# Tiles of x scaled one at a time by two engines, a load held until x arrives, a residual in halves

## The chip, the cores and the metric

The kernel runs on all 8 cores of one Trainium2 chip. Each core has TensorE (PE, matrix products and transposes into PSUM), VectorE (DVE), ScalarE (ACT), GpSimd (POOL) and SyncE (SP, which here only issues DMAs). The engines run their own instruction streams and meet by semaphores. The metric is the device time of the slowest core, in microseconds.

## The reference

A transformer block on x of shape (4, 1024, 128): an attention whose weights come from a small network, then a mixture of 16 experts of which 8 are taken per token, and a shared expert.

```
def attn(x, W1, b1_, W2, b2_):          # x is layernorm(x)
    h = jnp.tanh(jnp.einsum('btd,ed->bte', x, W1) + b1_)
    s = jnp.einsum('bte,oe->bto', h, W2) + b2_
    e = jnp.exp(s - jnp.max(s, axis=1, keepdims=True))
    return jnp.cumsum(e * x, axis=1) / jnp.cumsum(e, axis=1)

def ffn(x, gate_w, w_gate, w_up, w_down, sw_gate, sw_up, sw_down):   # x is layernorm(x)
    scores = jax.nn.sigmoid(_l2norm(xf) @ _l2norm(gate_w).T)
    topk_scores, topk_idx = jax.lax.top_k(scores, 8)
    combine = one_hot(topk_idx) weighted by topk_scores / sum(topk_scores)
    y = einsum(silu(xf @ w_gate[e]) * (xf @ w_up[e]), w_down[e])      # for each expert e
    return sum_e combine[e] * y[e] + silu(xf @ sw_gate) * (xf @ sw_up) @ sw_down

x = x + attn(_layernorm(x), ...)
x = x + ffn(_layernorm(x), ...)
```

## The kernel before, in words

Two cores share a sequence of 1024 tokens. Each loads all of it as eight tiles of 128 tokens, two tiles to a piece (pieces 0 to 3), and gives out the 512 tokens of its own half, tiles 4 to 7. Every engine's stream is written out by hand, so the order in the code is the order in its queue.

First stage. SP loads pieces 0 and 2 of x (L198), W1 (L199), the gate and up weights of the experts in two loads (L201, L202), the down weights (L203) and a selection matrix (L205). ACT's queue loads pieces 1 and 3 (L214) and two small tensors. For each piece DVE takes the statistics (`spread1`, L384), adds epsilon (`plus_eps1`, L389, tile `var_eps`), POOL raises to the power -1/2 (L327, tile `rstd`), and DVE makes a bias for ACT (`shift`, L394). The scaled tile is `xn`: ACT makes tiles 0 to 3 (`scaled`, L222, which needs the shift), DVE makes tiles 4 to 7 (L419, which needs only the mean and POOL's result). PE turns two tiles of a piece (`turn_xn`, L641) into PSUM; ACT copies pieces 0 and 2 out (`turned`, L227), DVE pieces 1 and 3 (L425), to `xnt`. PE multiplies by W1 (`hidden`, L646), ACT takes tanh (`hidden_of`, L231) and PE the product with -w2 (`score`, L652). A product of fp32 operands with a 256 or 64 wide result is two instructions in the profile for each call; a transpose is one.

While PE does this DVE goes on to the router's weights (L434 to L438) and then to two casts of the first half of the gate and up weights (`gu_hi`, L442), which wait for the first of the two loads. Only after them, in its queue, comes `low_row` (L446), the smallest score of each row. From it follow the maximum over all tokens, the weights exp(s - max), prefix sums, and the attention result plus x, `att` (L490), for the core's own four tiles.

Second stage. DVE normalizes `att` to `xf` in two pieces (L504), PE turns each (`turn_xf`, L721), ACT and DVE split it into a high and a low part (`xft_hi`, L272; `xft_lo`, L521), and PE starts the experts' products (L736, L737, L740). The residual, that is `att` itself, is put into the PSUM banks of the result by products with the identity (L714), between `turn_num` and `turn_xf`.

In places PE runs products of constants whose results nobody reads (`keep_warm`, L630), in the numbers given by the WARM constants: 14 at the start, one (`WARM_COPY`) behind the turn of piece 0, seven (`WARM_ATT`) ahead of the residual and one (`WARM_NORM`) behind it.

Of the kernel before, what the change touches and what calls it, by code (L numbers as in the profile page):

```python
# [10 lines left out]
TILES = OWN // P  # L11
# [14 lines left out]
NORM_EPS = 1e-12  # L26

WARM_COPY = 1
WARM_START, WARM_TOP, WARM_WEIGHT, WARM_DEN, WARM_NUM, WARM_ATT, WARM_NORM = 14, 2, 4, 2, 1, 7, 1  # L30

C_W1, C_COLUMNS, C_ALL = P, 3 * P, 3 * P + 4
# [3 lines left out]
def attention_moe_kernel(nc: bass.Bass, x, small, gate_w, pair_select, gate_up, down_w, out):  # L37
# [8 lines left out]
    with ctx:  # L46
# [141 lines left out]
        def tile(t):  # L188
            return slice(t * P, (t + 1) * P)
# [5 lines left out]
        @block.sync  # L195
        def _(sp):
            for k in range(0, PIECES, 2):
                sp.dma_start(xin[:, tiles_of(k), :].rearrange("p t d -> p (t d)"), x[k]).then_inc(x_loaded[k], 16)  # L198
            sp.dma_start(w1t[:], small[:, C_W1:C_W1 + P]).then_inc(s["w1_in"], 16)  # L199
            half = PAIRS * CHUNK_W // 2  # L200
            sp.dma_start(gu[:, 0:half], gate_up[:, 0:half]).then_inc(s["gu_in_a"], 16)  # L201
            sp.dma_start(gu[:, half:GU], gate_up[:, half:GU]).then_inc(s["gu_in_b"], 16)  # L202
            sp.dma_start(dn[:], down_w).then_inc(s["dn_in"], 16)  # L203
            sp.wait_ge(s["select_zero"], 1)
            sp.dma_start(select_f[0:2 * E, :], pair_select).then_inc(s["select_in"], 16)  # L205
            sp.wait_ge(s["result_dve"], 1)
            sp.dma_start(out[:, piece(1)], result_t[:, piece(1)]).then_inc(s["stored"], 16)
            sp.wait_ge(s["stored"], 32)

        @block.scalar  # L210
        def _(act):
# [7 lines left out]

            def scaled(t):
                return nc.scalar.activation(xn[:, t, :], xin[:, t, :], ACT.Identity, bias=shift1[:, t:t + 1],  # L222
                                            scale=rstd1[:, t:t + 1])

            def turned(k):
                act.wait_ge(s["xnt_ps"], k + 1)
# [2 lines left out]
            def hidden_of(k):  # L229
                act.wait_ge(s["hid_ps"], k + 1)  # L230
                nc.scalar.activation(hid[:, piece(k)], ps_hid[k][:, 0:PW], ACT.Tanh,  # L231
                                     bias=b1_col).then_inc(s["hid_set"], 1)

            act.wait_ge(s["shift1_set"], 1)
            scaled(0)
            scaled(1).then_inc(s["xn_act"], 1)
            act.wait_ge(s["shift1_set"], 2)
            scaled(2)
            turned(0)
            scaled(3).then_inc(s["xn_act"], 1)  # L240
            act.wait_ge(s["columns_in"], 16)
            nc.scalar.activation(neg_w2[:], w2_col, ACT.Identity, scale=-1.0).then_inc(s["negated"], 1)
            hidden_of(0)
            turned(2)
            hidden_of(1)
            hidden_of(2)
            hidden_of(3)

# [127 lines left out]
        def _(dve):  # L376
# [25 lines left out]
            def plus_eps1(k):  # L402
                plus_eps(bn1, var_eps1, k, "spread1_set", "stats1_set")

            spread1(0)
            plus_eps1(0)
            spread1(1)
            plus_eps1(1)
            shift(0)
            spread1(2)  # L410
            shift(1)
            plus_eps1(2)
            spread1(3)
            plus_eps1(3)

            def scaled(k):
                dve.wait_ge(s["rstd1_set"], k + 1)
                for t in piece_tiles(k):
                    last = nc.vector.tensor_scalar(xn[:, t, :], xin[:, t, :], bn1[:, t, MEAN:MEAN + 1], rstd1[:, t:t + 1],  # L419
                                                   ALU.subtract, ALU.mult)  # L420
                last.then_inc(s["xn_dve"], 1)

            def turned(k):
                dve.wait_ge(s["xnt_ps"], k + 1)
                nc.vector.tensor_copy(xnt[:, piece(k)], ps_xnt[k][:, 0:PW]).then_inc(s["xnt_dve"], 1)  # L425

            scaled(2)
            turned(1)
            scaled(3)
            turned(3)  # L430

            dve.wait_ge(s["gate_w_in"], 16)
            nc.vector.tensor_tensor(gw_sq[:], gw[:], gw[:], ALU.mult).then_inc(s["gw_dve"], 1)  # L434
# [189 lines left out]
        def _(pe):  # L624
# [8 lines left out]
            keep_warm(WARM_START, 7)  # L633

            def turn_xn(k):
                if k < 2:
                    pe.wait_ge(s["xn_act"], k + 1)
                else:
                    pe.wait_ge(s["xn_dve"], k - 1)
                for t in piece_tiles(k):  # L640
                    last = nc.tensor.transpose(ps_xnt[k][:, tile(t - k * PIECE_TILES)], xn[:, t, :], ident[:])  # L641
                last.then_inc(s["xnt_ps"], 1)

            def hidden(k):
                pe.wait_ge(s["xnt_dve" if k % 2 else "xnt_act"], k // 2 + 1)
                mm(ps_hid[k][:, 0:PW], w1t[:], xnt[:, piece(k)], start=True, stop=True).then_inc(s["hid_ps"], 1)  # L646

# [6 lines left out]

            pe.wait_ge(s["ident_set"], 1)
            turn_xn(0)
            keep_warm(WARM_COPY, 7)
            pe.wait_ge(s["w1_in"], 16)
            hidden(0)  # L660
            turn_xn(1)
            turn_xn(2)
            hidden(1)
            turn_xn(3)
            hidden(2)

            pe.wait_ge(s["negated"], 1)
            score(0)
            hidden(3)
            score(1)  # L670
            score(2)
            score(3).then_inc(s["score_ps"], 1)
            keep_warm(WARM_TOP, 4)
# [32 lines left out]
            mm(ps_top[:, 0:E], gw[:], gw_diag[:], start=True, stop=True).then_inc(s["gwt_ps"], 1)  # L706
            keep_warm(WARM_NUM, 0)
            turn_num(1)
            keep_warm(WARM_ATT, 4)

            pe.wait_ge(s["inv_den_set"], 1)
            pe.wait_ge(s["att_set"], TILES)
            for t in range(TILES):
                mm(ps_y[t // PIECE_TILES][:, tile(t % PIECE_TILES)], att[:, t, :], ident[:],  # L714
                   start=t % PIECE_TILES == 0, stop=False)
            keep_warm(WARM_NORM, 4)

            def turn_xf(p):
# [190 lines left out]
```

## Time and profile before

| | before |
|---|---|
| time, median of 3 runs | 48.21 us (48.17 to 48.52) |
| profiled execution | 47.79 us |
| its span, slowest core (core 3) | 45.9 us |
| spans of the eight cores | 45.3 to 45.9 us |
| PE busy | 41.0 us (89% of the span) |
| VectorE busy | 29.6 us (64%) |
| GpSimd busy | 27.4 us (60%) |
| ScalarE busy | 23.2 us (51%) |
| read from HBM | 2.44 MB |

The span goes from the first to the last instruction of the slowest core; the profiled execution's own time is 1.9 us longer. All times in rows are microseconds from the start of that core's span, and core 3 is meant where no core is named. PEld is PE's loading of weights, which runs beside its products. "Busy" is a mean over stages with different limits, so it doesn't say what bounds a stage; the chain that ended last and the waits ahead of an instruction do.

### The profile page before, as it was taken

The page shows a single profiled execution, that of the slowest core. Times are in us where ns is not written, and L with a number is a line of the kernel's source. Part 1 is how long each engine was busy: PE and PEld are TensorE (multiplying, and loading weights), DVE is VectorE, ACT ScalarE, POOL GpSimd, SP SyncE. Part 2 cuts the span into 40 slices and gives each one's busy share as a digit, 9 for nine tenths or more (in the row PEclk, how much of TensorE's full clock was granted, in tenths as well). Part 3 has the DMA queues.
Part 4 walks back from the last instruction along what each step waited for, and adds up shares of the span by engine and source line. Part 5 has one row for each costly group of instructions (what it writes and reads, how often), then busy time and mean ns, then how long its engine had stood idle before and what let it go on. Part 6 is the DMA issues. An engine that isn't in the chain of part 4 may idle for free.

```text
span 45.9 us, 737 instructions; the slowest of 8 cores (45.3 to 45.9 us)
## 1 busy us (share of the span) xinstructions
PE 41.0 (89%) x232; PEld 30.8 (67%) x232; DVE 29.6 (64%) x101; ACT 23.2 (51%) x46; POOL 27.4 (60%) x36
## 2 busy tenths in 40 slices
PE   0999997799998899997999999999999999999700
PEld 0333343479855767595999878868898889899500
DVE  2206675559247899988537999899960975297210
ACT  0066197745508999504208759459812939414300
POOL 4950967002910899560670059999999999992000
PEclk9999999999999999999999999999999999999999
DMA  0098699999300000000000000000000000000042
GB/s 0 21 348 126 110 214 228 272 329 366 99 11 0 0 0 0 7 0 0 14 0 0 0 0 0 0 0 0 0 0 0 0 0 0 14 0 0 0 148 80
DMA packets 1667, 2.74 MB, mean 60 GB/s; under 512 B 336, under 2 KB 1248, under 8 KB 1664
## 3 DMA queue, kind: packets, MB, share of 16 engines
q1 hardware_dynamic: 1056, 2.29, 18.2%
q10 hardware_dynamic: 608, 0.40, 2.8%
q8 instruction: 2, 0.03, 0.3%
q14 instruction: 1, 0.01, 0.1%
HBM read 2.44 MB, written 0.26 MB: 59 GB/s over the span
## 4 chain that ended last, share of the span: by engine, by line
PE 77%; DVE 11%; issue 2%; POOL 2%; ACT 1%
PE bank L630 13%; PE bank L736 9%; PE bank L740 9%; PE bank L737 9%; PE bank L646 5%; PE bank L809 5%; PE bank L783 4%; PE bank L805 4%; PE bank L806 4%; PE bank L652 4%; PE bank L682 3%; DVE att L490 2%; DVE bn L384 2%; POOL rstd L350 2%; PE bank L641 2%
## 5 line engine op out<-in xcount | busy, mean ns | idle before, releaser
L630 PE MATMUL bank<-warm 128*128 128x512 bf16 x32 | 10.7, 472 | 1.1 <-DVE warm L378 1.1
L372 POOL TENSOR_TENSOR h_lo<-hfull,h_hi 128x512 fp32r<-128x512 f32 x7 | 8.8, 1292 | 0.1
L338 POOL TENSOR_TENSOR gu_lo<-gu,gu_hi 128x256 fp32r<-128x256 f32 (+1 forms) x9 | 6.1, 703 | 2.3 <-DVE xw L456 2.3
L736 PE MATMUL bank<-xft_hi,gu_hi 128*128 128x512 f32 (+1 forms) x20 | 7.4, 373 | 0.0
L630 PEld LDWEIGHTS bank<-warm 128*128 128x128 bf16 x32 | 3.7, 121 | 5.3 <-issue 3.3
L737 PE MATMUL bank<-xft_hi,gu_lo 128*128 128x512 f32 (+1 forms) x20 | 7.1, 360 | 0.0
L740 PE MATMUL bank<-xft_lo,gu_hi 128*128 128x512 f32 (+1 forms) x20 | 7.0, 366 | 0.0
L276 ACT ACTIVATE silu<-bank 128x512 f32<-128x512 f32 x8 | 4.7, 594 | 3.1 <-PE bank L740 3.0
L553 DVE TENSOR_TENSOR hfull<-prod,bank 128x512 f32<-128x512 f32 x7 | 4.7, 683 | 2.2 <-PE bank L783 2.2
L280 ACT CAST h_hi<-hfull 128x512 fp32r<-128x512 f32 x7 | 4.2, 618 | 2.0 <-DVE hfull L553 1.9
L548 DVE TENSOR_TENSOR prod<-silu,bank 128x512 f32<-128x512 f32 x7 | 4.8, 684 | 0.1
L360 POOL TENSOR_TENSOR dn_lo<-dn,dn_hi 128x640 fp32r<-128x640 f32 (+1 forms) x2 | 2.8, 1434 | 3.1 <-DVE comb_hl L593 3.1
L805 PE MATMUL bank<-h_hi,dn_hi 128*128 128x256 f32 x16 | 4.2, 280 | 0.0
L806 PE MATMUL bank<-h_hi,dn_lo 128*128 128x256 f32 x16 | 4.2, 279 | 0.0
L737 PEld LDWEIGHTS bank<-xft_hi,gu_lo 128*128 128x128 f32 x20 | 3.8, 189 | 0.5
L740 PEld LDWEIGHTS bank<-xft_lo,gu_hi 128*128 128x128 f32 x20 | 3.6, 188 | 0.6
L736 PEld LDWEIGHTS bank<-xft_hi,gu_hi 128*128 128x128 f32 x20 | 3.8, 188 | 0.4
L327 POOL TENSOR_TENSOR rstd<-var_eps,minus_half 128x2 f32<-128x2 f32 x4 | 2.7, 702 | 2.0 <-DVE var_eps L389 2.0
L809 PE MATMUL bank<-h_lo,dn_hi 128*128 128x256 f32 x16 | 3.6, 287 | 0.0
L384 DVE BATCH_NORM_STATS2 bn<-xin 128x6 f32<-128x256 f32 x4 | 1.7, 426 | 2.3 <-DMA xin<-x 2.3
L646 PE MATMUL bank<-xnt,w1t 128*128 128x256 f32 x8 | 2.6, 409 | 0.6 <-ACT xnt L227 0.3
L806 PEld LDWEIGHTS bank<-h_hi,dn_lo 128*128 128x128 f32 x16 | 3.0, 188 | 0.1
(122 smaller groups left out, 79.1 us busy)
## 6 DMA issues: line engine op xcount, KB each, us to landing
gu<-gate_up SPq DMA_DIRECT2D x1, 576.0 KB, 9.1
dn<-down_w SPq DMA_DIRECT2D x1, 576.0 KB, 10.4
gu<-gate_up SPq DMA_DIRECT2D x1, 512.0 KB, 7.9
xin<-x ACTq DMA_DIRECT2D x2, 128.0 KB, 3.7
xin<-x SPq DMA_DIRECT2D x2, 128.0 KB, 3.3
select_f<-pair_select SPq DMA_DIRECT2D x1, 128.0 KB, 10.1
out_t<-result_t ACTq DMA_DIRECT2D x1, 128.0 KB, 1.8
out_t<-result_t SPq DMA_DIRECT2D x1, 128.0 KB, 1.7
```

The source lines that it names most:

```text
L276: nc.scalar.activation(silu[c][:], ps_gate[c % 2][:], ACT.Silu).then_inc(s["silu_set"], 1)
L338: nc.gpsimd.tensor_tensor(gu_lo[:, cols], gu[:, cols], word(gu_hi[:, cols]), ALU.subtract).then_inc(s["gu_lo_set"], 1)
L372: nc.gpsimd.tensor_tensor(h_lo[c][:], hfull[c][:], word(h_hi[c][:]), ALU.subtract).then_inc(s["h_lo_pool"], 1)
L548: nc.vector.tensor_tensor(prod[c][:], silu[c][:], ps_up[c % 2][:], ALU.mult).then_inc(s["prod_set"], 1)
L630: mm(bank[free][:], warm[:], warm[:].unsqueeze(1).broadcast_to([P, TILES, P]), start=True, stop=True)
L646: mm(ps_hid[k][:, 0:PW], w1t[:], xnt[:, piece(k)], start=True, stop=True).then_inc(s["hid_ps"], 1)
L736: mm(out_[:, tokens], gu_hi[:, cols], xft_hi[:, tokens], start=True, stop=False)
L737: mm(out_[:, tokens], gu_lo[:, cols], xft_hi[:, tokens], start=False, stop=False)
L740: return mm(out_[:, tokens], gu_hi[:, first:first + P], xft_lo[:, tokens], start=False, stop=True)
L805: mm(ps_y[p][:, 0:PW], dn_hi[:, cols], h_hi[c][:, piece(p)], start=False, stop=False)
L806: mm(ps_y[p][:, 0:PW], dn_lo[:, cols], h_hi[c][:, piece(p)], start=False, stop=False)
L809: return mm(ps_y[p][:, 0:PW], dn_hi[:, c * D:(c + 1) * D], h_lo[c][:, piece(p)], start=False, stop=c == LAST)
```

## The change

Six edits, none of which changes what is computed.

1. Tiles of `xn` are divided anew. ACT makes tiles 1 and 5 (`XN_ACT`), DVE makes 0, 2, 3, 4, 6 and 7 (`XN_DVE`). Each tile is signalled by itself, and `turn_xn` waits tile by tile where it waited for a piece.
2. DVE's queue in the first stage is written in a new order. The statistics of piece 2 stand ahead of shift(0), shifts 1 and 3 are gone (shift(2) is new), and the tiles' scalings stand between the statistics.
3. Piece 3 of `xnt` is copied by ACT and no more by DVE.
4. PE turns piece 1 right behind piece 0, ahead of hidden(0), and the warm-up product there is gone. Hidden(2) and hidden(3) each stand behind a score.
5. SP waits for x's first piece ahead of the first gate/up load.
6. The residual is added in two halves, each when its two tiles of `att` are there, with two warm-up products ahead of each half and two behind. Before, there were seven ahead of all of it and one behind.

```diff
-WARM_COPY = 1
-WARM_START, WARM_TOP, WARM_WEIGHT, WARM_DEN, WARM_NUM, WARM_ATT, WARM_NORM = 14, 2, 4, 2, 1, 7, 1
+
+XN_ACT, XN_DVE = (1, 5), (0, 2, 3, 4, 6, 7)
+WARM_START, WARM_TOP, WARM_WEIGHT, WARM_DEN, WARM_NUM, WARM_ATT, WARM_NORM = 14, 2, 4, 2, 1, 2, 2
...
+            sp.wait_ge(x_loaded[0], 16)
             sp.dma_start(gu[:, 0:half], gate_up[:, 0:half]).then_inc(s["gu_in_a"], 16)
...
             def scaled(t):
-                return nc.scalar.activation(xn[:, t, :], xin[:, t, :], ACT.Identity, bias=shift1[:, t:t + 1],
-                                            scale=rstd1[:, t:t + 1])
+                act.wait_ge(s["shift1_set"], 1 if t < TILES else 2)
+                nc.scalar.activation(xn[:, t, :], xin[:, t, :], ACT.Identity, bias=shift1[:, t:t + 1],
+                                     scale=rstd1[:, t:t + 1]).then_inc(s["xn_act"], 1)
...
-            act.wait_ge(s["shift1_set"], 1)
-            scaled(0)
-            scaled(1).then_inc(s["xn_act"], 1)
-            act.wait_ge(s["shift1_set"], 2)
-            scaled(2)
+            scaled(1)
             turned(0)
-            scaled(3).then_inc(s["xn_act"], 1)
+            scaled(5)
             act.wait_ge(s["columns_in"], 16)
             nc.scalar.activation(neg_w2[:], w2_col, ACT.Identity, scale=-1.0).then_inc(s["negated"], 1)
             hidden_of(0)
             turned(2)
             hidden_of(1)
+            turned(3)
             hidden_of(2)
             hidden_of(3)
...
+            def scaled(t):
+                dve.wait_ge(s["rstd1_set"], t // PIECE_TILES + 1)
+                nc.vector.tensor_scalar(xn[:, t, :], xin[:, t, :], bn1[:, t, MEAN:MEAN + 1], rstd1[:, t:t + 1],
+                                        ALU.subtract, ALU.mult).then_inc(s["xn_dve"], 1)
...
             def turn_xn(k):
-                if k < 2:
-                    pe.wait_ge(s["xn_act"], k + 1)
-                else:
-                    pe.wait_ge(s["xn_dve"], k - 1)
                 for t in piece_tiles(k):
+                    pe.wait_ge(s["xn_act" if t in XN_ACT else "xn_dve"],
+                               XN_ACT.index(t) + 1 if t in XN_ACT else XN_DVE.index(t) + 1)
                     last = nc.tensor.transpose(ps_xnt[k][:, tile(t - k * PIECE_TILES)], xn[:, t, :], ident[:])
                 last.then_inc(s["xnt_ps"], 1)
...
+            def residual(p):
+                pe.wait_ge(s["att_set"], PIECE_TILES * (p + 1))
+                for t in piece_tiles(p):
+                    mm(ps_y[p][:, tile(t - p * PIECE_TILES)], att[:, t, :], ident[:], start=t % PIECE_TILES == 0,
+                       stop=False)
+
+            pe.wait_ge(s["inv_den_set"], 1)
             keep_warm(WARM_ATT, 4)
-
-            pe.wait_ge(s["inv_den_set"], 1)
-            pe.wait_ge(s["att_set"], TILES)
-            for t in range(TILES):
-                mm(ps_y[t // PIECE_TILES][:, tile(t % PIECE_TILES)], att[:, t, :], ident[:],
-                   start=t % PIECE_TILES == 0, stop=False)
+            residual(0)
+            keep_warm(WARM_ATT, 4)
+            residual(1)
             keep_warm(WARM_NORM, 4)
```

DVE's queue in the first stage, from the statistics of piece 1 (the first row) to the router's weights (`gw_sq`): `bn` are statistics, `xn` a scaling, `xnt` a copy out of PSUM. Before is marked -, the change +.

```order
 L384 BN_STATS bn<-xin 128x6
 L389 TENSOR_SCALAR var_eps<-bn 128x2
-L394 SCALAR_TENSOR_TENSOR shift<-bn,rstd 128x2
 L384 BN_STATS bn<-xin 128x6
 L394 SCALAR_TENSOR_TENSOR shift<-bn,rstd 128x2
+L407 TENSOR_SCALAR xn<-xin,bn,rstd 128x128
 L389 TENSOR_SCALAR var_eps<-bn 128x2
+L407 TENSOR_SCALAR xn<-xin,bn,rstd 128x128 x2
 L384 BN_STATS bn<-xin 128x6
 L389 TENSOR_SCALAR var_eps<-bn 128x2
```

The first shift moved behind the statistics of piece 2, and three tiles' scalings (0, 2 and 3) came in ahead of the statistics of piece 3.

PE's queue from the warm-up at the start to the last score, before and then with the change: `xn` in a row's inputs is a transpose, `xnt` the hidden product and `hid` the scores, one row's count being of tiles.

```order
L630 MATMUL bank<-warm 128x512 x14
L641 MATMUL bank<-ident,xn 128x128 x2
L630 MATMUL bank<-warm 128x512
L646 MATMUL bank<-xnt,w1t 128x256
L641 MATMUL bank<-ident,xn 128x128 x4
L646 MATMUL bank<-xnt,w1t 128x256
L641 MATMUL bank<-ident,xn 128x128 x2
L646 MATMUL bank<-xnt,w1t 128x256
L652 MATMUL bank<-neg_w,hid 128x64 x2
L646 MATMUL bank<-xnt,w1t 128x256
L652 MATMUL bank<-neg_w,hid 128x64 x6
```

With the change the same stretch reads as follows.

```order
L630 MATMUL bank<-warm 128x512 x14
L639 MATMUL bank<-ident,xn 128x128 x4
L647 MATMUL bank<-xnt,w1t 128x256
L639 MATMUL bank<-ident,xn 128x128 x2
L647 MATMUL bank<-xnt,w1t 128x256
L639 MATMUL bank<-ident,xn 128x128 x2
L653 MATMUL bank<-neg_w,hid 128x64 x2
L647 MATMUL bank<-xnt,w1t 128x256
L653 MATMUL bank<-neg_w,hid 128x64 x2
L647 MATMUL bank<-xnt,w1t 128x256
L653 MATMUL bank<-neg_w,hid 128x64 x4
```

Piece 1's transposes moved ahead of the first hidden product, the single warm-up went, and the third hidden product moved from ahead of the first scores to behind them.

## Rows read from the trace of the kernel before

**Rows 1.** The page's chain that ended last: shares of the span by engine.
```profile
PE 77%; DVE 11%; issue 2%; POOL 2%; ACT 1%
```

**Rows 2.** The chain in order of time: start us, us, what.
```profile
1.13 5.67 PE bank L630 x14
...
21.18 0.44 PE bank L721 x2
```

**Rows 3.** Timeline, DVE: start us, us, engine line op out<-in xcount [idle before <-releaser].
```profile
3.82 0.43 DVE L384 BATCH_NORM_STATS2 bn<-xin 128x6 f32<-128x256 f32 x1 [2.33 <-DMA xin<-x]
...
6.02 0.16 DVE L394 SCALAR_TENSOR_TENSOR shift<-bn,rstd 128x2 f32<-128x2 f32 x1 [0.17 <-POOL rstd L327]
6.10 0.16 DVE L389 TENSOR_SCALAR var_eps<-bn 128x2 f32<-128x2 f32 x1
...
8.50 0.42 DVE L425 COPY xnt<-bank 128x256 f32<-128x256 f32 x1 [0.83 <-PE bank L641]
...
10.99 0.74 DVE L442 CAST gu_hi<-gu 128x512 fp32r<-128x512 f32 x2
12.56 0.17 DVE L446 TENSOR_REDUCE low_row<-bank 128x1 f32<-128x8 f32 x1 [0.83 <-PE bank L652]
```

**Rows 4.** Timeline, POOL, the powers of the first normalization.
```profile
4.61 1.38 POOL L327 TENSOR_TENSOR rstd<-var_eps,minus_half 128x2 f32<-128x2 f32 x2 [1.66 <-DVE var_eps L389]
6.34 1.37 POOL L327 TENSOR_TENSOR rstd<-var_eps,minus_half 128x2 f32<-128x2 f32 x2 [0.35 <-DVE var_eps L389]
```

**Rows 5.** Timeline, ACT.
```profile
5.55 1.26 ACT L222 ACTIVATE xn<-xin,shift,rstd 128x128 f32<-128x128 f32 x3 [1.40 <-DVE shift L394]
7.06 0.37 ACT L227 COPY xnt<-bank 128x256 f32<-128x256 f32 x1 [0.25 <-PE bank L641]
...
11.28 0.47 ACT L231 ACTIVATE hid<-bank,columns 128x256 f32<-128x256 f32 x1 [0.41 <-PE bank L646]
...
15.63 1.32 ACT L263 CAST gu_hi<-gu 128x512 fp32r<-128x512 f32 x3
```

**Rows 6.** Timeline, PE, first stage.
```profile
6.64 0.38 PE L641 MATMUL bank<-ident,xn 128*128 128x128 f32 x2
...
10.59 0.65 PE L646 MATMUL bank<-xnt,w1t 128*128 128x256 f32 x2
11.08 1.45 PE L652 MATMUL bank<-neg_w,hid 128*128 128x64 f32 x12
```

**Rows 7.** Timeline of core 0, DVE.
```profile
3.19 0.43 DVE L384 BATCH_NORM_STATS2 bn<-xin 128x6 f32<-128x256 f32 x1 [1.70 <-DMA xin<-x]
...
5.86 0.43 DVE L384 BATCH_NORM_STATS2 bn<-xin 128x6 f32<-128x256 f32 x1 [0.97 <-DMA xin<-x]
6.21 0.14 DVE L394 SCALAR_TENSOR_TENSOR shift<-bn,rstd 128x2 f32<-128x2 f32 x1
```

**Rows 8.** The page's DMA issues: KB each, median us from issue to landing.
```profile
dn<-down_w SPq DMA_DIRECT2D x1, 576.0 KB, 10.4
gu<-gate_up SPq DMA_DIRECT2D x1, 512.0 KB, 7.9
```

**Rows 9.** Line 201 (first gate/up load) on core 1: time to landing.
```profile
DMA to landing us min/median/max: 8.2/8.2/8.2
```

**Rows 10.** Timeline, PE, around the residual.
```profile
17.92 1.67 PE L630 MATMUL bank<-warm 128*128 128x512 bf16 x7
19.43 1.05 PE L714 MATMUL bank<-ident,att 128*128 128x128 f32 x8
...
21.48 0.36 PE L736 MATMUL bank<-xft_hi,gu_hi 128*128 128x256 f32 x1
```

**Rows 11.** Timeline, DVE and ACT around the residual.
```profile
19.59 0.60 DVE L504 TENSOR_SCALAR xf<-att,bn,rstd 128x128 f32<-128x128 f32 x2
...
20.96 0.37 ACT L272 CAST xft_hi<-bank 128x256 fp32r<-128x256 f32 x1 [2.01 <-PE bank L721]
```

**Rows 12.** Windows: PE, PEld, DVE, ACT, POOL busy us, PEclk, DMA share, GB/s.
```profile
4.00:4.75 0.75, 0.75 (x3) 0.30 (x2) 0.71 (x3) 0.15 (x1) 0.14 (x1) 1.00 0.22 33
```

More of the change, by code:

```diff
@@ L408, in _ @@
             plus_eps1(1)
+            spread1(2)
             shift(0)
-            spread1(2)
-            shift(1)
+            scaled(0)
             plus_eps1(2)
+            scaled(2)
+            scaled(3)
             spread1(3)
             plus_eps1(3)
[L416 to L421, printed above, removed]
+            shift(2)
+            scaled(4)
             def turned(k):
@@ L425, in turned @@
                 nc.vector.tensor_copy(xnt[:, piece(k)], ps_xnt[k][:, 0:PW]).then_inc(s["xnt_dve"], 1)
-            scaled(2)
             turned(1)
-            scaled(3)
-            turned(3)
+            scaled(6)
+            scaled(7)
             dve.wait_ge(s["gate_w_in"], 16)
@@ L644, in hidden @@
             def hidden(k):
-                pe.wait_ge(s["xnt_dve" if k % 2 else "xnt_act"], k // 2 + 1)
+                if k == 1:
+                    pe.wait_ge(s["xnt_dve"], 1)
+                else:
+                    pe.wait_ge(s["xnt_act"], {0: 1, 2: 2, 3: 3}[k])
                 mm(ps_hid[k][:, 0:PW], w1t[:], xnt[:, piece(k)], start=True, stop=True).then_inc(s["hid_ps"], 1)
@@ L657, in _ @@
             turn_xn(0)
-            keep_warm(WARM_COPY, 7)
+            turn_xn(1)
             pe.wait_ge(s["w1_in"], 16)
             hidden(0)
-            turn_xn(1)
             turn_xn(2)
@@ L664, in _ @@
             turn_xn(3)
-            hidden(2)
             pe.wait_ge(s["negated"], 1)
             score(0)
+            hidden(2)
+            score(1)
             hidden(3)
-            score(1)
             score(2)
```

## The prediction, made before the changed kernel had run

> **What bounds the kernel now.** I read the page first, then the chain of work in order of time, then the timeline around the places that the diff touches. By the page's chain [rows 1] TensorE (PE) carries 77% of the end and VectorE (DVE) 11%: no kernel that waits for memory. The chain in order of time falls into three stretches. Up to 12.56 us, where `low_row` starts [rows 3], it runs through the first normalization, the transposes, the hidden product and the scores. Then comes a string of short steps that each wait for the one before. From 21.18 us on [rows 2] PE runs without a hole until the last copy. The change leaves that last stretch as it is, so what is won or lost is won by starting it earlier or later, and the string before it moves as a whole with `low_row`. The question is how early `low_row` can start, and whether the residual edit moves the first product.
>
> **What paces the first stage.** x's first piece lands and DVE starts at 3.82 us; its statistics, GpSimd's (POOL's) power (a pair in 1.38 us, so 0.69 to 0.70 each [rows 4]) and the shift lead to ScalarE's (ACT's) three scalings from 5.55 us, 0.39 apart and 0.48 long [rows 5]; the second is written at 6.43, and PE turns piece 0 at 6.64 [rows 6]. Later DVE holds things up: it copies piece 1 only at 8.50 [rows 3], and scales tiles 6 and 7 after that. Hidden(3) starts at 10.59, and the twelve score instructions (two for a tile, 1.45 us for all with 0.27 for one, so 0.107 apart) fill PE from 11.08 [rows 6]. `low_row` follows the start of the last of them, 12.25, by 0.31 us.
>
> **The change there, worked out.** I redo the queues with distances from the same rows. A DVE statistics step holds a successor that needs its result 0.46 us (its 0.43 and a gap), any other 0.35 (5.86 to 6.21 on core 0 [rows 7]); a small DVE step holds the next 0.08 (6.02 to 6.10); a scaling holds the next 0.26 and lasts 0.34 (two take 0.60 [rows 11]); var_eps to POOL takes 0.24 (6.10 to 6.34), and POOL's end to DVE 0.03 (5.99 to 6.02). The third statistics step moves ahead of shift(0). It starts at 4.90 and frees DVE at 5.25, so shift(0) still starts at 5.35, when the power is there. Then scaled(0) 5.43, var_eps(2) 5.69, scaled(2) 6.02, scaled(3) 6.28, statistics(3) 6.54, var_eps(3) 7.00, shift(2) 7.08, scaled(4) 7.16, the copy of piece 1 at 7.42 instead of 8.50. POOL's fourth power runs from 7.24 to 7.94, so scaled(6) starts at 7.97, scaled(7) at 8.23 and is written at 8.57. ACT writes scaled(1) at 6.04, copies piece 0 at 7.06 as before, and has tile 5 at 7.82, where its fourth scaling stood.
>
> On PE the fourteen warm-ups end at 6.64 and still set the first transpose. Four transposes, 0.11 each, go to 7.08; two of them stand where a warm-up and nothing else stood. Hidden(0) starts near 7.58 as before, since it needs ACT's copy (7.06 and 0.37). Tiles 4 and 5 follow at 8.08, hidden(1) at 8.30, and tile 7 is turned at 8.84, set by its scaling. Score(0) 8.95, hidden(2) 9.38, score(1) 9.87, hidden(3) 10.30, with 0.43 for four score instructions and 0.49 from a hidden product to what follows (10.59 to 11.08). ACT's copies of piece 2 (8.72) and of piece 3 (9.45 to 9.82), the latter taken over from DVE, are there in time. The last tanh starts 0.69 us after its product, as before (10.59 to 11.28 [rows 5]), at 10.99, and ends at 11.46. Score(3) now waits for it: 11.53 with its last instruction at 11.85, and `low_row` at about 12.19 with the usual gap and 0.03 for the wait. Against 12.56 this is **0.37 us earlier**. The bound is then the chain from x's landing through POOL, and the last tanh.
>
> **The held loads.** Behind SyncE's new wait stand both gate/up loads, the down load and the selection load. The first is issued at about 3.87 instead of 2.15 us. Its data goes into DVE's two casts (0.74 us, now from 10.99), which stand ahead of `low_row`: they must start by 12.19 - 0.77 = 11.42. It lands at 2.15 + 7.9 = 10.05 now [rows 8]. How much of the 1.72 us carries through isn't shown: at most all, landing at 11.77, at least nothing. I take 0.5, since the load, issued at 2.15, moves almost nothing before 4.75 (33 GB/s from 4.00 to 4.75 us [rows 12]), while an x load goes from issue at 0.78 to DVE's start at 3.82. So it lands near 10.6, with 0.8 us to spare. Of the others the down weights take longest (issued at 3.09, 10.4 to landing: 13.5 [rows 8]); 1.72 more is 15.2, before ACT's first cast of any of them at 15.63 [rows 5]. That cover hides them; without it ACT would be late for its work at 20.96.
>
 By that rule the whole 1.72 us carries over and the first stage gains nothing here; the rows of before leave both readings open.
>
> **The residual by halves.** Now seven warm-ups start at 17.92, the eight residual instructions at 19.43 [rows 10], then one warm-up; piece 0's scalings are written at 20.19 (19.59 and 0.60 [rows 11]). A warm-up takes 0.215 (1.67 less one's 0.38, over six). In the new order two warm-ups end at 18.35, the first half (0.45) at 18.80, two warm-ups at 19.23, the second half at 19.68, two warm-ups at 20.11. So piece 0 can be turned as soon as it is scaled. But the first product stands behind the turn of piece 1, which waits for DVE until 21.18 [rows 2], and starts at 21.48. Its own wait, for ACT's cast (20.96 and 0.37 [rows 11]), ends only 0.15 before that: at most 0.02 us comes of it. I take 0.
>
> **Sum.** 0.37 + 0 = 0.37 us. The profiled execution took 47.79 us (span 45.9), so 47.42 by its own time; the median of the runs, 48.21, is 0.42 above it, so **47.84 us**. This kernel's measurement can tell about 1%, 0.48 us: the forecast lies inside that.
>
> **Rivals.** (1) *A late third piece.* Shift(0), and everything after it, now stands behind the third statistics step. On core 0 that step waited for x until 5.86 [rows 7], which cost little, since only shift(1) and pieces 2 and 3 were behind it. In the new order from 5.86: shift(0) 6.21, scaled(0) 6.29, var_eps(2) 6.55, scaled(2) 6.63, scaled(3) 6.89, statistics(3) 7.15, var_eps(3) 7.61, the power to 8.55, scaled(7) 8.84 instead of 8.23. `low_row` is near 12.80, and the time **48.45 us**; if it strikes some executions only, 48.1. It eats of the gain from a start of about 5.25 on and turns it into a loss from 5.65. For it: one core of eight in one execution, and the slowest core is the time. Against it: the gate/up load that ran beside such stragglers is held. Chance 0.24.
>
> (2) *The held load becomes the bound*, and the kernel slower. Core 1's took 8.2 us to landing [rows 9]. If all of it counts from 3.87, it lands at 12.07, the casts end 0.77 later at 12.84, and `low_row` is 0.28 later than now: **48.5 us**. It decides from a landing of 11.79. For it: nothing shows that the queue was idle for another reason than the load's own latency. Against it: that latency would be 2.6 us to the first bytes. Chance 0.08.
>
> (3) *The clock.* The first fourteen warm-ups take 5.67 us [rows 2], 0.41 apart, mostly at the 1.2 GHz level; the seven later ones are 0.215 apart, the 2.4 GHz level. The edit takes away one warm-up near 6.86 and two of eight near 18 to 20, and leaves PE idle from 20.5 to 21.18. If the clock fell in the first stage, the sixteen score instructions, 1.7 us at 0.107, would take up to twice as long: 48.21 - 0.37 + 1.7 = 49.5 us. Against it: the PE work left is nearly the same and packed closer. Chance 0.05. TensorE: Matmul & The Clock Gate in the Trainium skill (Part 4: PE-mode transpose) says that transposes don't count as busy as matmuls do, which speaks for this rival where they take a warm-up's place.
>
> (4) *The x loads profit too*, so that DVE starts earlier. With a start at 3.4, between core 0's 3.19 [rows 7] and 3.82, scaled(7) comes 0.4 earlier and PE's own queue is the bound: **47.4 us**. But x's first piece has landed before gate/up data moves, so only scatter would bring this. Chance 0.13.
>
> The forecast itself, 47.6 to 48.05, has 0.50.
>
> **How the numbers follow.** The range takes in the forecast, rival 4's end and most of rival 1: 47.35 to 48.45; rivals 2 and 3 and the tails of the others, about 0.16, are outside. Faster by over 1% is below 47.73: rival 4 and 0.19 of the forecast's 0.50, 0.32. Slower by over 1% is above 48.69: rival 3 and tails of 1 and 2, 0.09. The rest, 0.59, is within 1%.
>
> **What would show it.** In the changed kernel's profile: `low_row` near 12.2 us; scaled(6) starting just after POOL's fourth power; score(3) preceded by a wait for the last tanh; the casts done well before `low_row`, whose wait is put down to PE; the first product 8.9 us after `low_row`, as now. Wrong would be: DVE waiting for x ahead of the third statistics step past 5.3 on the slowest core; a DMA wait ahead of the casts; warm-ups 0.43 apart after 7 us; or a first product nearer to `low_row` by more than 0.05, so that the residual's place did matter.

## The result, and the profile after

| | before | changed |
|---|---|---|
| time, median | 48.19 us (48.05 to 48.52, 4 runs) | 47.67 us (47.49 to 47.74, 4 runs) |
| ratio to before | | 0.9876, 95% interval 0.9841 to 0.991 |
| profiled execution, span | 47.79, 45.9 us | 47.49, 45.5 us |

In a second comparison the changed kernel took 47.79 us against 48.30 (ratio 0.9899, 0.9859 to 0.9939). The gain is 0.5 us, a bit over 1%; by the intervals it is between 0.3 and 0.8. The forecast was 47.84. The kernel before has one run more here than when the prediction was made, so its median is 48.19 and no more 48.21.

The profile of the changed kernel, slowest core (core 3 again). The timeline of VectorE, the answer to [rows 3]; columns are start, duration, engine, line, operation, tiles, and the idle time before with what ended it:

```profile
3.39 0.43 DVE L384 BATCH_NORM_STATS2 bn<-xin 128x6 f32<-128x256 f32 x1 [1.90 <-DMA xin<-x]
...
4.47 0.42 DVE L384 BATCH_NORM_STATS2 bn<-xin 128x6 f32<-128x256 f32 x1
4.93 0.16 DVE L394 SCALAR_TENSOR_TENSOR shift<-bn,rstd 128x2 f32<-128x2 f32 x1
...
7.65 0.61 DVE L407 TENSOR_SCALAR xn<-xin,bn,rstd 128x128 f32<-128x128 f32 x2
...
8.86 0.74 DVE L442 CAST gu_hi<-gu 128x512 fp32r<-128x512 f32 x2
12.04 0.17 DVE L446 TENSOR_REDUCE low_row<-bank 128x1 f32<-128x8 f32 x1 [2.44 <-PE bank L653]
```

`low_row` starts at 12.04 instead of 12.56. The casts of the held load begin at 8.86, two us earlier than before, and VectorE then idles 2.44 us until PE's scores are there. PE and ScalarE in the same stage, against [rows 5, 6]:

```profile
6.52 0.60 PE L639 MATMUL bank<-ident,xn 128*128 128x128 f32 x4
...
10.13 0.65 PE L647 MATMUL bank<-xnt,w1t 128*128 128x256 f32 x2
...
10.81 0.47 ACT L234 ACTIVATE hid<-bank,columns 128x256 f32<-128x256 f32 x1 [0.40 <-PE bank L647]
...
11.34 0.66 PE L653 MATMUL bank<-neg_w,hid 128*128 128x64 f32 x4 [0.17 <-ACT hid L234]
```

The last scores now wait for the last tanh, as foreseen. And PE around the residual, against [rows 10]:

```profile
18.70 0.61 PE L713 MATMUL bank<-ident,att 128*128 128x128 f32 x4
19.14 0.59 PE L630 MATMUL bank<-warm 128*128 128x512 bf16 x2
19.70 0.44 PE L726 MATMUL bank<-ident,xf 128*128 128x128 f32 x2
20.64 0.44 PE L726 MATMUL bank<-ident,xf 128*128 128x128 f32 x2 [0.50 <-DVE xf L504]
20.84 0.37 PE L741 MATMUL bank<-xft_hi,gu_hi 128*128 128x256 f32 x1
```

ScalarE's cast of piece 0, for which the first product (20.84) waits too, against [rows 11]:

```profile
20.18 0.37 ACT L272 CAST xft_hi<-bank 128x256 fp32r<-128x256 f32 x1 [1.74 <-PE bank L726]
```

The first product stands 8.80 us behind `low_row`; before it was 8.92 (21.48 less 12.56). It starts 0.20 us after the turn of piece 1 (20.64), not 0.30 as before. The cast starts 8.14 us behind `low_row` instead of 8.40, and its end lies 0.29 us ahead of the product instead of 0.15.

The landings, from the page's DMA part (columns as in [rows 8]). The first gate/up load took 7.9 us before; now, issued at 3.39 instead of 2.15 us, it takes 5.0 on this core:

```profile
dn<-down_w SPq DMA_DIRECT2D x1, 576.0 KB, 8.6
gu<-gate_up SPq DMA_DIRECT2D x1, 512.0 KB, 5.0
```

**What the eight cores show together.** Each core's trace gives one point, and a few distances fit them. In what follows "x" is VectorE's start on x's first piece, and "the third piece" its start on x's third. In the order of the kernel before, `low_row` starts 5.92 to 6.00 us after the first transpose on 28 of 32 cores (the kernel before and three kernels with its order of the first stage), and that transpose starts 2.75 us after x where the warm-ups are done by then. The other four cores are 6.09 to 6.19 behind it. All four belong to kernels without the wait, and on each of them a load was late: `columns` came after 8.3 us on all four, W1 after 7.3 on two of them, and the third piece started at 5.79 on one. Core 4 of the kernel with the residual in halves shows it (ScalarE):

```profile
6.88 0.49 ACT L222 ACTIVATE xn<-xin,shift,rstd 128x128 f32<-128x128 f32 x1
8.48 0.20 ACT L242 ACTIVATE neg_w<-columns 128x1 f32<-128x1 f32 x1 [1.10 <-DMA columns<-small]
```

With the new order `low_row` starts at the latest of: the first transpose + 5.52, x + 8.28, the third piece + 6.80. Together with the casts' start + 0.67, where these come late, this fits 31 of the 32 cores of four kernels to 0.03 us, and the last to 0.05; the four have the wait, fourteen warm-ups and this order (the changed kernel twice, the old residual block, the copy on VectorE). So the order gains about 0.4 us whichever limits: 5.92 to 6.00 became 5.52 behind the warm-ups, and 8.69 (5.94 + 2.75) became 8.28 behind x, which is 0.41.

Medians and ratios below leave out executions that ran with a lower clock on one die or over 1.5% above the fastest of their kernel; for two kernels (twelve warm-ups without the wait, and with it one load lower) only one of the latter kind was profiled, with a granted clock of 0.993 or more on every core, and its trace is used for landings and for what single cores waited for.

### The profile page after: what moved, and what is told of

It reads as the page before. It is cut to its first block, busy times and chain, and to the rows that moved or that the text cites. A ratio compares the mean times of both kernels' runs of the same rounds, so it can differ in the third digit from the quotient of the medians.

```text
span 45.5 us, 730 instructions; the slowest of 8 cores (44.7 to 45.5 us)
## 1 busy us (share of the span) xinstructions
PE 40.2 (88%) x229; PEld 30.6 (67%) x229; DVE 29.5 (65%) x102; ACT 22.3 (49%) x45; POOL 27.5 (61%) x36
## 3 DMA queue, kind: packets, MB, share of 16 engines
HBM read 2.44 MB, written 0.26 MB: 59 GB/s over the span
## 4 chain that ended last, share of the span: by engine, by line
PE 76%; DVE 10%; ACT 3%; issue 2%; POOL 2%
PE bank L630 13%; PE bank L745 9%; PE bank L741 9%; PE bank L742 9%; PE bank L647 5%; PE bank L814 5%; PE bank L788 4%; PE bank L810 4%; PE bank L811 4%; PE bank L653 3%; PE bank L682 3%; DVE att L490 2%; DVE bn L384 2%; POOL rstd L350 2%; PE bank L639 1%
## 5 line engine op out<-in xcount | busy, mean ns | idle before, releaser
L630 PE MATMUL bank<-warm 128*128 128x512 bf16 x29 | 9.9, 478 | 1.1 <-DVE warm L378 1.1
L810 PEld LDWEIGHTS bank<-h_hi,dn_hi 128*128 128x128 f32 x16 | 3.0, 188 | 0.1
L788 PE MATMUL bank<-comb_t,select 128*128 128x512 f32 x8 | 3.1, 407 | 0.0
```

The source lines that it names most:

```text
L630: mm(bank[free][:], warm[:], warm[:].unsqueeze(1).broadcast_to([P, TILES, P]), start=True, stop=True)
L788: mm(ps_comb[c % 2][:], select[:, tile(c)], comb_t[:], start=True, stop=True).then_inc(s["comb_ready"], 1)
L810: mm(ps_y[p][:, 0:PW], dn_hi[:, cols], h_hi[c][:, piece(p)], start=False, stop=False)
```

## The experiments

Two theories at first. A: the order of the first stage and the earlier turn of `xf` give the gain, and the wait gives next to nothing. B: the wait does much of it, by clearing the queues for x.

**The wait taken out of the changed kernel.**

```diff
-            sp.wait_ge(x_loaded[0], 16)
```

> The changed kernel without SyncE's wait, all else as changed. Theory A (the new order of the first stage gives the gain, the wait gives next to nothing): time within 0.1 us of the changed kernel's 47.67, the third statistics step on VectorE starting at about 4.4 to 5.4 us as with the wait. Theory B (the wait clears the queues for x's third piece, which landed at 3.9 to 5.3 us with it against 4.4 to 5.8 before, and the third piece now leads the chain): the third statistics step 0.4 to 0.5 us later on most cores and on one past 5.6, low_row on the slowest core at 12.3 to 12.7 us instead of 12.0 to 12.1, time 47.9 to 48.3.

47.91 us against 48.23 for before: ratio 0.9922 (0.9882 to 0.9962). The same distances hold to 0.04 us on seven of the eight cores. On the eighth, core 3, `columns` came only at 8.1 us, and `low_row`, at 12.10, was 0.29 us later than they give. x's third piece came late on some cores; core 0's timeline:

```profile
3.37 0.43 DVE L383 BATCH_NORM_STATS2 bn<-xin 128x6 f32<-128x256 f32 x1 [1.88 <-DMA xin<-x]
...
5.50 0.43 DVE L383 BATCH_NORM_STATS2 bn<-xin 128x6 f32<-128x256 f32 x1 [0.96 <-DMA xin<-x]
```

By x alone `low_row` would start at 11.65 there; it started at 12.30, 6.80 after the third piece. The intervals of this ratio and of the changed kernel's overlap, so this time alone does not decide. The pair with twelve warm-ups, further down, does.

**The old residual block put back**, with its seven and one warm-ups, and **the halves alone in the kernel before**.

```diff
-            residual(0)
-            keep_warm(WARM_ATT, 4)
-            residual(1)
+            pe.wait_ge(s["att_set"], TILES)
+            for t in range(TILES):
+                mm(ps_y[t // PIECE_TILES][:, tile(t % PIECE_TILES)], att[:, t, :], ident[:],
+                   start=t % PIECE_TILES == 0, stop=False)
```

> The changed kernel with the residual added in one block as before, seven warm-ups ahead of it and one behind. Theory A (turning piece 0 of xf as soon as it is scaled brings ScalarE's cast 0.26 us earlier, and that cast, not the turn of piece 1, held the first product): the first product 8.91 us after low_row on every core instead of 8.80, piece 0 turned 0.26 us later relative to low_row, time 0.1 us above the changed kernel. Theory B (my prediction's, that the cast gives 0.02 at most and the 0.11 us come from something else upstream, as an earlier split of the router's weights): first product still 8.80 after low_row, same time as the changed kernel.

> The kernel before with the residual in halves and its 2, 2 and 2 warm-ups as the only edit. Theory A (earlier cast frees the first product): the first product 8.80 us after low_row instead of 8.91, low_row where it was, time 0.1 us below before. Theory B: no change in that distance and in the time.

With the old block the first product is 8.91 to 8.92 us after `low_row` on all eight cores, and its turn, cast and start read as before the change (core 4):

```profile
20.54 0.38 PE L721 MATMUL bank<-ident,xf 128*128 128x128 f32 x2
21.18 0.44 PE L721 MATMUL bank<-ident,xf 128*128 128x128 f32 x2 [0.25 <-DVE xf L504]
21.47 0.36 PE L736 MATMUL bank<-xft_hi,gu_hi 128*128 128x256 f32 x1
```

```profile
20.96 0.37 ACT L272 CAST xft_hi<-bank 128x256 fp32r<-128x256 f32 x1 [2.00 <-PE bank L721]
```

With the halves in the kernel before it is 8.80 to 8.82 on all eight. Times: 47.84 (ratio 0.9925, 0.9896 to 0.9954) and 48.19 (0.9987, 0.996 to 1.0014) against 48.23. The distance is settled, 0.11 us, and it is this edit's. As time 0.11 us is too little to be told from none by these runs.

**Fewer warm-ups, no halves**: the kernel before with four instead of seven ahead of the block.

```diff
-WARM_START, WARM_TOP, WARM_WEIGHT, WARM_DEN, WARM_NUM, WARM_ATT, WARM_NORM = 14, 2, 4, 2, 1, 7, 1
+WARM_START, WARM_TOP, WARM_WEIGHT, WARM_DEN, WARM_NUM, WARM_ATT, WARM_NORM = 14, 2, 4, 2, 1, 4, 1
```

> The kernel before with four warm-ups ahead of the residual (still in one block) instead of seven, as the only edit. The residual needs all four tiles of att, ready at low_row + 6.44, so PE reaches xf's piece 0 about 0.35 us sooner, at low_row + 7.65 to 7.7 (its scaling is written at 7.62). Theory A (only the moment at which piece 0 is turned matters, and fewer warm-ups bring it as well as the halves do): the first product 8.80 us after low_row instead of 8.91. Theory B (the halves are needed): 8.86 or later.

8.80 to 8.81 us on all eight cores, time 48.29 against 48.30. On core 3, whose `low_row` was at 13.00:

```profile
20.77 0.38 PE L721 MATMUL bank<-ident,xf 128*128 128x128 f32 x2
21.62 0.44 PE L721 MATMUL bank<-ident,xf 128*128 128x128 f32 x2 [0.46 <-ACT xft_hi L272]
21.81 0.37 PE L736 MATMUL bank<-xft_hi,gu_hi 128*128 128x256 f32 x1
```

The halves aren't needed for it: PE only has to be free when piece 0 of `xf` is scaled, and four warm-ups in place of seven see to that as well.

**The wait alone in the kernel before.**

```diff
+            sp.wait_ge(x_loaded[0], 16)
             sp.dma_start(gu[:, 0:half], gate_up[:, 0:half]).then_inc(s["gu_in_a"], 16)
```

> The kernel before with SyncE's wait for x's first piece as the only edit. Theory A (the wait is worth nothing in the old order, since shift(0) does not wait for the third piece): low_row at 12.3 to 12.6 us, time within 0.1 us of before. Theory B (the queues without the load bring x's first piece or the copies earlier too): 0.2 us faster. Rival: the casts, which then start near 11, become late on the core with the slowest load (11.3 us landing or later) and cost up to 0.1 us.

48.08 against 48.23 us, ratio 0.997 (0.9944 to 0.9996): faster by 0.15 us, with an interval that just leaves out none. All its cores lie on the old distances (5.92 to 5.96 behind the first transpose), so the wait doesn't shorten the old chain. What it can do is keep small loads from being late: of the 24 cores with the old order and without the wait four were held that way, of these eight none. That this is where the 0.15 us come from is not shown: four of the eight cores happened to be limited by the warm-ups, with `low_row` at 12.74 to 12.85, and these set the profiled time.

**The changed kernel again, and the third statistics step behind shift(0) and scaled(0).**

```diff
-            spread1(2)
             shift(0)
             scaled(0)
+            spread1(2)
```

> The changed kernel once more, beside the kernels of this call. What the traces so far give: low_row starts at the latest of three times, the first transpose + 5.52 us, VectorE's start on x's first piece + 8.28, and its start on the third piece + 6.80 (before: the first transpose + 5.94). If that holds, every core here obeys it within 0.05 us. Theory B of the first runs (the wait brings the third piece about 0.5 us sooner): third piece started at 4.4 to 5.3 on all cores. Time 47.6 to 47.9 against 48.2 to 48.3 for before.

> The changed kernel with shift(0) and scaled(0) ahead of the third statistics step again. Worked out with the distances of the rows: the statistics step then starts 0.34 us after shift(0), that is 1.87 after x's start, and everything behind is 0.21 us later: low_row = x's start + 8.49 on cores that x limits, the first transpose + 5.52 on those that the warm-ups limit, and the third piece's start + 6.62 where that is late. Theory A (the edit's place ahead of shift(0) is worth its 0.2 us on the cores that x limits): time 0 to 0.15 us above the changed kernel. Theory B (rival 1: late third pieces held by shift(0) cost more than the place gives): time 0.1 us or more below it.

47.79 and 47.76 us against 48.30: no difference in time. The distance is as worked out (core 0: x at 3.50, `low_row` at 11.97, so 8.47 instead of 8.28). The step's place ahead of shift(0) thus gains 0.19 us on cores that x limits and nothing on those that the warm-ups limit. Behind a late third piece it would lose: from that step to `low_row` it is 6.60 us here and 6.80 there, but no piece was late in this profile. The repeat showed a case that I had as a rival, the held load being late. Core 1, timeline of VectorE:

```profile
9.16 0.14 DVE L438 TENSOR_SCALAR gw_n_floor<-gw_n 16x1 f32<-16x1 f32 x1
11.65 0.76 DVE L442 CAST gu_hi<-gu 128x512 fp32r<-128x512 f32 x2 [2.34 <-DMA gu<-gate_up]
12.32 0.16 DVE L446 TENSOR_REDUCE low_row<-bank 128x1 f32<-128x8 f32 x1
```

By x (3.69) it would have been 11.97; the load cost this core 0.35 us. `low_row` follows the casts without a wait. In the same execution the clock's late rise held core 5 longer still, to 12.48.

**Twelve warm-ups at the start**, run twice.

```diff
-WARM_START, WARM_TOP, WARM_WEIGHT, WARM_DEN, WARM_NUM, WARM_ATT, WARM_NORM = 14, 2, 4, 2, 1, 2, 2
+WARM_START, WARM_TOP, WARM_WEIGHT, WARM_DEN, WARM_NUM, WARM_ATT, WARM_NORM = 12, 2, 4, 2, 1, 2, 2
```

> The changed kernel with 12 warm-up products at the start instead of 14. On the cores that the clock's late rise limits (rise after 5.9 us) the first transpose waits for the fourteen; with 12 it should come at 6.0 to 6.3. Theory A (the clock rises when it did anyway, between 4 and 7.2 us): first transposes at 5.6 to 6.3 us on all cores, low_row then mostly at x's start + 8.28, 11.6 to 12.2, time 0.2 to 0.3 us below the changed kernel. Theory B (the two products were needed for the rise): on some cores the transposes, hidden and score products run at the 1.2 GHz level for longer, low_row there past 12.7, time 0.3 us or more above it.

> The changed kernel with 12 warm-up products at the start, a second time, as the partner of the next two. In the first run of it no core's clock rose after 5.3 us, so the case that matters was not seen. Theory A (the rise comes when it comes, and with 12 a late one costs no more than the slow products in the meantime): with a rise after 6 us on a core, low_row there at 12.1 to 12.5; time 47.4 to 47.7. Theory B (with 12 a late rise comes later still): low_row past 12.7 on such a core and a time above 47.8 in a part of the executions.

47.52 us (beside 47.79 for the changed kernel and 48.30 for before) and 47.46 (before 48.21); both ratios are 0.9853 (0.9809 to 0.9896 and 0.9815 to 0.9891). No first transpose was held by the warm-ups past 6.3 us. The second run had a late rise of the clock on core 4. The granted clock in the rows reads 1.00 there as everywhere, so the level is taken from the spacing: a warm-up every 0.43 us at the 1.2 GHz level, every 0.215 at the 2.4 GHz level. The last four warm-ups were still at the lower level, and so were the four transposes, 0.60 us elsewhere:

```profile
4.53 1.91 PE L630 MATMUL bank<-warm 128*128 128x512 bf16 x4
6.23 1.06 PE L639 MATMUL bank<-ident,xn 128*128 128x128 f32 x4
7.42 0.67 PE L647 MATMUL bank<-xnt,w1t 128*128 128x256 f32 x2
```

By hidden(0) the clock was up. `low_row` there was at 12.18, 0.07 us later than x and the third piece ask for. That is theory A: a late rise costs little. Where x is early it costs more, but `low_row` still comes earlier than with fourteen. With all twelve warm-ups slow, `low_row` of such a core was at 11.91 in the first run and at 12.00 in the kernel without the wait below, where x alone asks for 11.75 and 11.63. With fourteen, late rises put it at 12.36 to 12.65.

The slowest core of the second run, core 5, was held by something else. Its third piece was late although the wait was in place, and `low_row` stood at 12.77, 6.79 behind it; core 2 was held in the same way, at 12.59:

```profile
5.98 0.43 DVE L384 BATCH_NORM_STATS2 bn<-xin 128x6 f32<-128x256 f32 x1 [1.39 <-DMA xin<-x]
6.33 0.14 DVE L394 SCALAR_TENSOR_TENSOR shift<-bn,rstd 128x2 f32<-128x2 f32 x1
```

This version is the fastest that was run. It beats the changed kernel by 0.27 us in the one comparison beside it, of six runs each, and the intervals of the two ratios overlap.

**Twelve warm-ups without the wait, and with the wait one load lower.**

The first kernel has only the line with the minus, the second both.

```diff
-            sp.wait_ge(x_loaded[0], 16)
             sp.dma_start(gu[:, 0:half], gate_up[:, 0:half]).then_inc(s["gu_in_a"], 16)
+            sp.wait_ge(x_loaded[0], 16)
             sp.dma_start(gu[:, half:GU], gate_up[:, half:GU]).then_inc(s["gu_in_b"], 16)
```

> The same with 12 warm-up products and without SyncE's wait. The warm-ups limit few cores here, so what x's pieces do shows in the time. Theory A (without the wait x's third piece lands about 0.6 us later, 4.2 to 5.8 us, and cores past 5.0 pay 1 to 1: low_row at the third piece + 6.80): time 0.2 us above that with the wait, low_row of the slowest core 12.2 to 12.5. Theory B (the scatter of the held load, which landed up to 11.6 us, costs as much as that): same time within 0.1 us.

> The same with 12 warm-up products, and SyncE's wait moved one load down: the first gate/up load is issued at 2.15 us, the second one and all behind it wait for x's first piece. Theory A (it is the mere traffic or the descriptors of the loads right behind x that hold back x's third piece, and the first load suffices for that): third piece at 4.4 to 5.8 us as without the wait. Theory B (the amount of queued work behind it matters): third piece at 4.0 to 4.5 on most cores, the load's landing at 8 to 9.5 us, and the time 0 to 0.1 us below that of the wait ahead of both.

47.91 us without the wait (ratio 0.9929, 0.9899 to 0.996), 47.71 with the wait lower (0.9889, 0.9854 to 0.9924), 47.46 with it ahead of both loads (0.9853, 0.9815 to 0.9891). The first interval and the last don't overlap: beside this order the wait is worth about 0.37 us (0.9929 less 0.9853, of 48.21). The middle one can't be told from either. Without the wait a load that I had not thought of was late too, the 2 KB of `columns` on ScalarE's queue. Core 2 of the kernel without the wait, timeline of ScalarE and PE:

```profile
7.94 0.38 PE L638 MATMUL bank<-ident,xn 128*128 128x128 f32 x2
...
9.47 0.20 ACT L240 ACTIVATE neg_w<-columns 128x1 f32<-128x1 f32 x1 [1.63 <-DMA columns<-small]
9.58 0.46 ACT L233 ACTIVATE hid<-bank,columns 128x256 f32<-128x256 f32 x1
...
10.18 0.63 PE L652 MATMUL bank<-neg_w,hid 128*128 128x64 f32 x4 [1.04 <-ACT hid L233]
```

The first tanh, for which PE's product was ready long before, started 1.3 us late and took all the rest with it: `low_row` was at 13.43, and this core set the time of its execution, 48.69 us. Core 4 of the kernel with the wait lower waited for `columns` until 9.50 in the same way.

The landings over all cores of all kernels, issue plus time to landing, median and latest, in us:

| load | with the wait (64 cores, 8 kernels) | without (40 cores, 5 kernels) |
|---|---|---|
| x, third piece | 4.3, 5.9 | 4.9, 5.8 |
| `columns`, 2 KB | 6.3, 7.2 | 7.1, 9.4 |
| `gate_w`, 8 KB | 6.5, 7.4 | 8.4, 10.7 |
| first gate/up load, 512 KB | 9.6, 11.6 | 9.9, 11.2 |

With the wait one load lower they were 4.7, 7.1, 8.3 and 9.6 (medians of eight cores). There the two small loads landed as late as without the wait, so the first load alone, in the queue behind x, is enough to hold them up. For the third piece eight cores of one execution, whose x came late as a whole (3.9 us in the median, against 3.5), don't decide. Holding the first load costs it nothing in the median. The tail of the third piece, 5.9 and 5.8, is no shorter with the wait.

**The copy of piece 3 back on VectorE.**

```diff
             hidden_of(1)
-            turned(3)
             hidden_of(2)
```

> The changed kernel (14 warm-up products) with the copy of piece 3 back on VectorE, behind scaled(7). By my reckoning of the queues the hidden product of piece 3 starts when PE is through with score(1), and either engine's copy is there by then. Theory A: low_row at the same distances (x + 8.28, first transpose + 5.52), time within 0.05 us of the changed kernel's. Theory B (taking the copy off VectorE is part of the gain): low_row 0.1 to 0.3 us later by these distances.

The distances are the same, as in theory A: x + 8.27 to 8.29, first transpose + 5.51 to 5.57 (core 1: x at 3.32, `low_row` at 11.61).

```profile
3.32 0.43 DVE L383 BATCH_NORM_STATS2 bn<-xin 128x6 f32<-128x256 f32 x1 [1.82 <-DMA xin<-x]
...
8.61 0.42 DVE L426 COPY xnt<-bank 128x256 f32<-128x256 f32 x1 [0.43 <-PE bank L639]
...
11.61 0.17 DVE L446 TENSOR_REDUCE low_row<-bank 128x1 f32<-128x8 f32 x1 [1.24 <-PE bank L650]
```

The time was 47.95 us against 48.21, ratio 0.9946 (0.9915 to 0.9978), less of a gain than the changed kernel's 0.9876 and 0.9899; the interval overlaps with the second of these and not with the first. The profiled execution gives no reason for it (its worst core, `low_row` at 12.65, was limited by the warm-ups), and the changed kernel was not run beside it. This stays open.

## Why the prediction came out as it did

**What bounds the kernel, and that everything hangs on `low_row`:** held. From the first product to the start of VectorE's last copy it is 21.73 to 21.82 us in every kernel here.

**The first stage, 0.37 us:** held, and it measured 0.41 behind x and 0.40 to 0.48 behind the warm-ups. The order of starts came out as worked out: the third statistics step 1.08 us after x's, scaled(6) held by the copy or by POOL's fourth power, the last tanh 0.68 us after its product, and a wait for it ahead of the last scores. The worked-out `low_row`, 8.37 us after x, measured 8.28. What I had not seen is that two starting points compete on each core, x and the end of the warm-ups; I took core 3's for both, and named x's chain as the new bound where on core 3 it was the warm-ups. The gain is the same behind either, so the sum did not suffer; that is luck. Of the 0.41 us behind x, 0.19 is the place of the third statistics step, and the copy of piece 3 gives nothing to the distances. The rest, and all of the 0.40 behind the warm-ups, comes from the new division of the tiles, the rest of VectorE's order and PE's order together; no run separates these.

**The held load, landing 0.5 us later (10.6):** wrong. Its median landing is 9.6 us with the wait and 9.9 without, though it is issued 1.2 us or more later. The bound "at least nothing" excluded an earlier landing without a reason. It changed no number of the sum, because the cover (0.8 us) was there on most cores. Nor did the other side stay away: on single cores the load landed at 11.3 and 11.6, and on one of them it cost 0.35 us. The Trainium skill's page DMA: Bandwidth & Descriptors (Anatomy of one DMA) gives its fixed cost for transfers that GpSimd issues, while this one is SyncE's. The prediction drew from it that the whole delay would carry over to the landing, and that did not show: the time from issue fell from 7.9 to 5.0 us on core 3, and from 7.7 to 6.05 in the median of all cores, so this part of it was no fixed cost of the transfer.

**The wait itself, for which the sum had no term:** this step failed. The prediction reckoned the held load only as a risk, and as help against late third pieces. In time the wait is worth about 0.37 us with twelve warm-ups. With it `columns` and `gate_w` landed 0.8 and 1.9 us earlier in the median and 2 to 3 us earlier at the latest, and no core of the 64 shows a wait for `columns`. Without it `low_row` came 0.16 to 0.29 us past its distance on five cores of 40, on each of which a small load was late, and 1.25 us past it on one. How much of the changed kernel's own 0.5 us is the wait's was not measured beside it.

**"The x loads profit too", a rival at 0.13:** half right. x's first piece starts VectorE no earlier (median 3.5 us either way), but the third lands 0.6 us earlier in the median.

**A late third piece, the rival at 0.24:** it struck with the wait in place too. It cost 0.28 us on core 4 of the changed kernel (a start at 5.35), and in one run of the kernel with twelve warm-ups it set the slowest core, as shown above. In the new order it held 3 of 48 cores with the wait by more than 0.1 us, and 2 of 16 without: too few to say that the wait makes it rarer. `low_row` comes 6.80 us after such a start, where the prediction had 6.94.

**The residual, "at most 0.02 us":** wrong by size, measured 0.11, on every core. The prediction saw that ScalarE's cast ended only 0.15 us ahead of the first product, and took the turn of piece 1, 0.30 us ahead, for what held it. The runs show that it was the cast. With the old block the product starts 0.13 to 0.15 us after the cast's end; where the cast ends 0.24 us or more ahead (the halves, or fewer warm-ups), the product starts 0.19 to 0.20 us after the turn of piece 1, 0.10 us earlier than before. So 0.15 us was no slack: about that much lies between the cast's end and the product's start even when nothing else holds it. What fills it the runs don't separate. The prediction had named this sign of being wrong, a first product nearer to `low_row` by more than 0.05 us.

**The clock, 0.05:** did not fall. All eight cores of the profiled execution had a granted clock of 1.0, and behind the four transposes that took the warm-up's place, which by the prediction's reading of the Trainium skill spoke for a fall, the hidden product took 0.67 us, as before. The clock rises late on some cores in any kernel, and that is a limit before and after.

**Sum:** 0.41 + 0.11 = 0.52 us by the distances, and 48.19 less 47.67 is 0.52. That these agree so well is in part luck: the intervals of the two comparisons reach from 0.43 to 0.77 us and from 0.29 to 0.68, and the distances leave out what late loads cost with the wait and without it. The forecast of 0.37 lacked 0.04 of the first term, all of the second, and any term for the wait.

## What to carry to other kernels

Where a chain of small steps starts from a load, try holding back the bulk loads behind it until it has landed. Here the first of them landed no later in the median (9.6 against 9.9 us, though at the latest 11.6 against 11.2), and the small loads on another queue, one of them with the biases, landed two to three us earlier at the latest. Keep an eye on the cores where the held load is late: on one it cost 0.35 us. Take points from all cores, not only the slowest, and fit distances: they showed three limits and an effect of 0.1 us that the times could not. Before calling an earlier operand worthless, ask what its consumer waited for last; here about 0.14 us lay between that and its start, and what looked like slack was none.

## What the runs showed of the hardware that was not expected

- A 512 KB load issued 1.2 us or more later landed 0.3 us earlier in the median (9.6 against 9.9), and a 2 KB load on another engine's queue landed 0.8 us earlier in the median (6.3 against 7.1) and 2.2 at the latest (7.2 against 9.4).
- The clock's rise to the 2.4 GHz level is not tied to the kernel: with warm-ups from 1.13 us in all, the fourteen of them ended between 5.6 and 7.3 us from core to core. In one trace without the wait (core 5) all fourteen ran at the pace of the 1.2 GHz level (6.15 / 14 = 0.44 us each), and the transposes came at 7.09:

```profile
1.14 6.15 PE L629 MATMUL bank<-warm 128*128 128x512 bf16 x14 [1.14 <-DVE warm L377]
7.09 0.64 PE L638 MATMUL bank<-ident,xn 128*128 128x128 f32 x4
```

- TensorE: Matmul & The Clock Gate of the Trainium skill (Part 1: The HAM clock gate) says that the same kernel can run a different number of slow matmuls from run to run. The traces agree: the warm-ups' end differs by 1.6 us between cores of like kernels, and it decided the slowest core in several executions, that of the changed kernel's profile among them.
